# Attention with group norm on eight cores: order of the y low parts and bias products, banks of y, place of the group means

### What is the reference?

```python
xg = x.reshape(b, G, c // G, n)            # G = 8, c = 512, n = 32 * 32
xn = ((xg - mean) * rsqrt(var + EPS)).reshape(b, c, n) * gamma[:, None] + beta[:, None]
q = einsum('oc,bcn->bon', wq, xn) + bq[:, None]
k = einsum('oc,bcn->bon', wk, xn) + bk[:, None]
v = einsum('oc,bcn->bon', wv, xn) + bv[:, None]
attn = softmax(einsum('bci,bcj->bij', q, k) * c ** -0.5, axis=-1)
out = einsum('bcj,bij->bci', v, attn)
out = einsum('oc,bcn->bon', wp, out) + bp[:, None]
return x + out.reshape(b, c, h, w)
```

### What does the change do?

The six banks of the ring begin with bank 0 instead of bank 1, so the first six jobs wait for other leftovers. Both group sums move between the first and the second pass of chunk 1 of the n weights. On VectorE the group steps come ahead of the low parts around them, and the normalised tiles and low part of chunk 3 are interleaved. The low parts of the first four y jobs precede the products for w and the constant; the key bias is cut in two halves placed around the low part of job 4, and its last step and the output bias follow the last low part. ScalarE waits for the output bias only ahead of the fifth score tile.

```diff
--- before.py
+++ after.py
@@ -103,7 +103,7 @@
         side = (bank[0], bank[RING + 1])
 
         def acc(job):
-            return bank[(job + 1) % RING]
+            return bank[job % RING]
 
         vec_loaded = sem("vec_loaded")
         qk_loaded, vp_loaded = ([sem(f"{w}{k}_loaded") for k in range(CT)] for w in ("qk", "vp"))
@@ -237,12 +237,12 @@
             def claim(job):
                 if job >= RING:
                     wait_drained(job - RING)
-                elif job < 3:
-                    pe.wait_ge(m_drained, job + 2)
-                elif job < 5:
-                    pe.wait_ge(n_drained, job - 2)
+                elif job == 0:
+                    pe.wait_ge(side_drained, 2)
+                elif job < CT:
+                    pe.wait_ge(m_drained, job + 1)
                 else:
-                    pe.wait_ge(side_drained, 2)
+                    pe.wait_ge(n_drained, job - CT + 1)
 
             def passes(l_hi, l_lo, r_hi, r_lo):
                 return ((l_hi, r_hi), (l_hi, r_lo), (l_lo, r_hi))
@@ -270,6 +270,9 @@
                 if k < CT - 1:
                     for m in range(3):
                         if m == 1:
+                            if first == VP and k == 1:
+                                group_sum(0, 0)
+                                group_sum(0, 1)
                             pe.wait_ge(lo_ready, k + 1)
                         for t in range(CT):
                             weight_step(banks, first, k, t, m)
@@ -288,8 +291,6 @@
                 weight_chunk(m_banks, QK, k, qk_hi_ready, qk_lo_ready, m_filled)
             for k in range(CT):
                 weight_chunk(n_banks, VP, k, vp_hi_ready, vp_lo_ready, n_filled)
-                if k < 2:
-                    group_sum(0, k)
 
             def image(b, more):
                 first = JOBS * b
@@ -426,9 +427,9 @@
                     act.activation(y_hi[:, c, half(h)], acc(first + n)[:, :], ACT.Identity,
                                    bias=u_col[:, c:c + 1]).then_inc(y_hi_ready, 1)
                 act.wait_ge(r_ready, b + 1)
-                if b == 0:
-                    act.wait_ge(vectors_ready, G_DONE)
                 for n in range(NT):
+                    if b == 0 and n == CT:
+                        act.wait_ge(vectors_ready, G_DONE)
                     scores_in(n)
                 exps(0, 0)
                 exps(0, 1)
@@ -568,23 +569,24 @@
                 step_of_fold(dve.transpose(dst.rearrange("p (b s) -> p b s", s=Q),
                                            total[:, 0:BL].unsqueeze(2).to_broadcast([P, BL, Q])))
 
-            def key_bias(nb):
-
-                for h in range(NH):
-                    for c in range(CT):
-                        if h > 0 and c == 0:
-                            dve.wait_ge(fold_step, steps)
-                        if c == 0:
-                            dve.tensor_scalar(r_part[:, :], x_in[:, c, half(h)], w_col[:, c:c + 1], None,
-                                              ALU.mult).then_inc(r_added, 1)
-                        else:
-                            dve.wait_ge(r_added, NH * CT * nb + CT * h + c)
-                            dve.scalar_tensor_tensor(r_part[:, :], x_in[:, c, half(h)], w_col[:, c:c + 1], r_part[:, :],
-                                                     ALU.mult, ALU.add).then_inc(r_added, 1)
-                    dve.wait_ge(r_added, NH * CT * nb + CT * h + CT)
-                    reduce_quads = over_partitions_of_quads(r_part[:, :], ALU.add, h * BL)
-                    dve.wait_ge(fold_step, steps)
-                    reduce_quads()
+
+            def key_bias_half(nb, h):
+                for c in range(CT):
+                    if h > 0 and c == 0:
+                        dve.wait_ge(fold_step, steps)
+                    if c == 0:
+                        dve.tensor_scalar(r_part[:, :], x_in[:, c, half(h)], w_col[:, c:c + 1], None,
+                                          ALU.mult).then_inc(r_added, 1)
+                    else:
+                        dve.wait_ge(r_added, NH * CT * nb + CT * h + c)
+                        dve.scalar_tensor_tensor(r_part[:, :], x_in[:, c, half(h)], w_col[:, c:c + 1], r_part[:, :],
+                                                 ALU.mult, ALU.add).then_inc(r_added, 1)
+                dve.wait_ge(r_added, NH * CT * nb + CT * h + CT)
+                reduce_quads = over_partitions_of_quads(r_part[:, :], ALU.add, h * BL)
+                dve.wait_ge(fold_step, steps)
+                reduce_quads()
+
+            def key_bias_out():
                 over_quads(ALU.add, NH * BL)
                 for q in range(QUADS):
                     done = dve.tensor_scalar(r_col[q * Q:(q + 1) * Q, :],
@@ -610,29 +612,40 @@
             channel_stats(0, 3)
             channel_means_out(0)
             m_in(1)
+            group_mean_in(0)
             vp_lo(1)
-            group_mean_in(0)
+            group_var_in(0)
             m_in(2)
             vp_lo(2)
-            group_var_in(0)
-            m_in(3)
             scale_shift(0)
             dve.wait_ge(norm_step, NORM_STEPS)
-            for c in DVE_NORMALISES:
-                normalise(c)
+            normalise(DVE_NORMALISES[0])
             vp_lo(3)
-            for c in range(CT):
+            m_in(3)
+            split_xn(0, 0)
+            normalise(DVE_NORMALISES[1])
+            for c in range(1, CT):
                 split_xn(0, c)
             for t in range(CT):
                 n_in(t)
             dve.wait_ge(bias_rows_loaded[1], 16)
             gate(wq_t_loaded, 16)
             weight_times_bias(u_col, wq_t_in, bk_row, range(CT))
-            dve.wait_ge(bias_rows_loaded[0], 16)
-            gate(wk_t_loaded, 16)
-            weight_times_bias(w_col, wk_t_in, bq_row, range(CT))
-            dve.tensor_tensor_reduce(out=bq_row, in0=bq_row, in1=bk_row, scale=1.0, scalar=0.0, op0=ALU.mult,
-                                     op1=ALU.add, accum_out=r_const[:, :]).then_inc(vectors_ready, 1)
+
+            def bias_products():
+                dve.wait_ge(bias_rows_loaded[0], 16)
+                gate(wk_t_loaded, 16)
+                weight_times_bias(w_col, wk_t_in, bq_row, range(CT))
+                dve.tensor_tensor_reduce(out=bq_row, in0=bq_row, in1=bk_row, scale=1.0, scalar=0.0, op0=ALU.mult,
+                                         op1=ALU.add, accum_out=r_const[:, :]).then_inc(vectors_ready, 1)
+                dve.wait_ge(vectors_ready, R_CONST_DONE)
+
+            def output_bias():
+                dve.wait_ge(bias_rows_loaded[2], 16)
+                gate(wp_rows_loaded, 16)
+                weight_times_bias(g_part, wp_rows_in, bv_row, range(CT))
+                dve.wait_ge(vectors_ready, G_PART_DONE)
+                dve.tensor_tensor(g_col[:, :], g_part[:, :], bp, ALU.add).then_inc(vectors_ready, 1)
 
             def image(b, more):
                 first = JOBS * b
@@ -705,17 +718,19 @@
                     dve.scalar_tensor_tensor(x_res[w % RES][:, cols], turned[:, cols], g_col[:, n % CT:n % CT + 1],
                                              x_res[w % RES][:, cols], ALU.add, ALU.add).then_inc(out_ready, 1)
 
+                for n in range(CT):
+                    y_in(n)
                 if b == 0:
-                    dve.wait_ge(vectors_ready, R_CONST_DONE)
-                    key_bias(0)
-                for n in range(YJ):
+                    bias_products()
+                    key_bias_half(0, 0)
+                y_in(CT)
+                if b == 0:
+                    key_bias_half(0, 1)
+                for n in range(CT + 1, YJ):
                     y_in(n)
-                    if b == 0 and n == CT - 1:
-                        dve.wait_ge(bias_rows_loaded[2], 16)
-                        gate(wp_rows_loaded, 16)
-                        weight_times_bias(g_part, wp_rows_in, bv_row, range(CT))
-                        dve.wait_ge(vectors_ready, G_PART_DONE)
-                        dve.tensor_tensor(g_col[:, :], g_part[:, :], bp, ALU.add).then_inc(vectors_ready, 1)
+                if b == 0:
+                    key_bias_out()
+                    output_bias()
                 for t in range(1, NT):
                     take_max(0, t)
                     if more and t % 2 == 1:
@@ -771,7 +786,9 @@
                     if c == 1:
                         output(3)
                 if more:
-                    key_bias(b + 1)
+                    for h in range(NH):
+                        key_bias_half(b + 1, h)
+                    key_bias_out()
                 for n in range(CT, VJ - (0 if more else 1)):
                     output(n)
                 if not more:
```

### What did one profiled run look like?

One profiled execution on the slowest core, in us unless ns is written; L12 is line 12 of the kernel. 1 busy time (PEld: TensorE's weight loads), 2 busy tenths in 40 slices (PEclk: granted clock), 3 DMA queues, 4 the chain that ended last, 5 costly groups with the idle time before them and its releaser, 6 DMA issues.

```text
span 312.2 us, 3351 instructions; the slowest of 8 cores (308.8 to 312.2 us)
## 1 busy us (share of the span) xinstructions
PE 293.9 (94%) x1265; PEld 239.8 (77%) x1265; DVE 215.6 (69%) x415; ACT 108.6 (35%) x159; POOL 2.3 (1%) x7
## 2 busy tenths in 40 slices
PE   6978789399999999999999999999999999999994
PEld 4766568288888888888888888888888888888883
DVE  2487899963468999999699552112699899973132
ACT  2442724012215945560740022222197347400000
POOL 0001000000000000000100000000000000000000
PEclk9997999889999999999999999999999999999998
DMA  6996303450000000000630450000000000016421
GB/s 172 305 337 197 136 36 132 153 185 0 0 0 2 1 1 2 0 0 0 156 116 0 107 164 0 0 2 0 0 0 2 0 1 1 2 41 177 116 72 67
DMA packets 9232, 20.93 MB, mean 67 GB/s; under 512 B 1024, under 2 KB 1280, under 8 KB 9216
## 3 DMA queue, kind: packets, MB, share of 16 engines
q1 hardware_dynamic: 9216, 20.72, 22.3%
HBM read 16.52 MB, written 4.19 MB: 66 GB/s over the span
## 4 chain that ended last, share of the span: by engine, by line
PE 80%; DVE 10%; DMA 4%; ACT 2%; issue 1%; SPq 1%; POOL 0%; DVEq 0%; ACTq 0%; POOLq 0%
PE bank L354 28%; PE bank L329 28%; PE bank L340 14%; PE bank L300 9%; DMA aux<-w_vp 4%; DVE score L541 2%; DVE stats L493 2%; DVE bank L582 1%; ACT xn_hi L385 1%; PE bank L265 1%; DVE at_lo L468 1%; ACT x_in L381 1%; SPq L153 1%; DVE bank L578 0%; DVE n_lo L468 0%
## 5 line engine op out<-in xcount | busy, mean ns | idle before, releaser
L354 PE MATMUL bank<-at_hi,yz_hi 128*128 128x512 f32 x128 | 50.0, 390 | 0.0
L354 PE MATMUL bank<-at_lo,yz_hi 128*128 128x512 f32 x128 | 49.8, 389 | 0.0
L329 PE MATMUL bank<-xn_hi,yz_hi 128*128 128x512 f32 x128 | 49.8, 389 | 0.0
L329 PE MATMUL bank<-xn_lo,yz_hi 128*128 128x512 f32 x128 | 49.8, 389 | 0.0
L329 PE MATMUL bank<-xn_hi,yz_lo 128*128 128x512 f32 x128 | 49.8, 389 | 0.0
L354 PE MATMUL bank<-at_hi,yz_lo 128*128 128x512 f32 x128 | 49.8, 389 | 0.0
L408 ACT ACTIVATE score<-bank,r_col 128x512 f32<-128x512 f32 x32 | 21.9, 686 | 37.4 <-PE bank L329 32.5
L468 DVE TENSOR_TENSOR at_lo<-score,at_hi 128x512 fp32r<-128x512 f32 (+1 forms) x37 | 27.8, 757 | 8.5 <-ACT at_hi L367 8.5
L300 PE MATMUL bank<-xn_hi,m_hi 128*128 128x512 f32 x64 | 25.9, 405 | 6.2 <-DVE yz_lo L643 4.8
L426 ACT ACTIVATE yz_hi<-bank,u_col 128x512 fp32r<-128x512 f32 x16 | 10.9, 690 | 56.5 <-PE bank L300 56.5
L653 DVE TENSOR_TENSOR bank<-score,bank 128x512 f32<-128x512 f32 x24 | 16.6, 694 | 20.1 <-ACT score L408 19.7
(11 more groups left out here) (84 smaller groups left out, 404.5 us busy)
## 6 DMA issues: line engine op xcount, KB each, us to landing
x_in<-x SPq DMA_DIRECT2D x8, 512.0 KB, 9.9
aux<-x SPq DMA_DIRECT2D x16, 256.0 KB, 4.2
out<-aux SPq DMA_DIRECT2D x15, 256.0 KB, 2.7
score<-w_qk SPq DMA_DIRECT2D x4, 512.0 KB, 8.1
aux<-w_vp SPq DMA_DIRECT2D x3, 512.0 KB, 15.4
score<-wq_t SPq DMA_DIRECT2D x1, 1024.0 KB, 12.8
score<-wk_t SPq DMA_DIRECT2D x1, 1024.0 KB, 5.3
score<-wp SPq DMA_DIRECT2D x1, 1024.0 KB, 5.1
```

The costliest lines, as they stand in the source:

```text
L329: last = pe.matmul(acc(first + S0 + n)[:, :], l, r, start=(k == 0 and m == 0), stop=(k == CT - 1 and m == 2))
L354: last = pe.matmul(acc(first + V0 + n)[:, :], l, r, start=(k == 0 and m == 0), stop=(k == NT - 1 and m == 2))
```

### How long did it take before?

| quantity | value |
|---|---|
| time, median of 3 runs | 314.1 us (313.62 to 331.29) |
| the profiled execution's time | 313.99 us |
| its span, slowest core | 312.2 us (all cores 308.8 to 312.2) |
| PE busy | 293.9 us (94%) |
| VectorE (DVE) busy | 215.6 us (69%) |
| ScalarE (ACT) busy | 108.6 us (35%) |
| chain that ended last | PE 80%, DVE 10%, DMA 4%, ACT 2% |
| granted TensorE clock, 20 to 30 us and 60 to 70 us | 0.83 in each |

### What was predicted before the run?

TensorE, busy 94% of the span, was taken to bound the kernel, so an earlier start of the score products counts: 1.4 + 6.4 + 1.8 = 9.6 us off 314.1 gives 304.5 us, range 302 to 307.5.

### Faster or slower?

The edit saved 2.7% of the run time.

| | before | after |
|---|---|---|
| time, median | 313.95 us (4 runs) | 305.5 us (305.09 to 305.93, 4 runs) |
| ratio after to before, 95% interval | | 0.9734 [0.9715, 0.9754] |
| the profiled execution: time, span | 313.99, 312.2 us | 305.09, 303.3 us |
| PE, DVE, ACT busy | 293.9, 215.6, 108.6 us | 293.1, 215.4, 108.5 us |

What follows compares the result with a forecast made beforehand.

Steps and rivals of the forecast that it cites:

- the low parts of y first: Ahead of y job 6: low parts before bias products and key bias remove TensorE's 4.78 us wait and low clock, 6.4 us.
- the low clock's price: In the 24 y matmuls after job 6's wait: 7.15 us instead of 5.6, so the low clock costs 1.6 us more.
- a term of 1.4 us: Ahead of the products of y: banks taken from bank 0 remove the 1.43 us wait for a low part of n.
- 1.8 us predicted: Chunks 1 to 3 of n: earlier second group sum removes chunk 3's 1.93 us wait; counted as 1.8 us.
- three stalls ahead of the scores: TensorE before the score products: waits of 1.43 us (bank), 4.78 us (job 6) and 1.93 us (chunk 3).
- Nothing moved came late: In the scores: last low part near 64 us, key bias near 66, both before their readers; maxima keep pace.
- The scenario in which VectorE would be late for the maxima: First half of scores: late maxima make TensorE wait for the drained bank, giving back nearly all: 312 us; within 2% 0.11.

### Why was the prediction right, and where its terms were off?

305.5 us was measured, 304.5 predicted, in a range of 302 to 307.5.

**Main cause: the low parts of y first.** The products y are made in eight jobs of 12 matmuls, 0 to 7, ahead of the score products. The step said that job 6 waited 4.78 us for VectorE, which had all bias products and the key bias to do before it freed the first y bank, and that the low clock after the wait cost another 1.6 us. It was right: in the kernel after, TensorE no longer stops ahead of job 6, and the last 24 matmuls of y take 5.44 us instead of 7.15. With that order alone the kernel took 307.21 us, a ratio of 0.9801, 6.2 us off 313.95 where 6.4 were predicted; with the order put back in the changed kernel it took 312.89 us, 7.2 us above the changed one. So three quarters or more of the 8.45 us come from this part, and the other two (banks, and the place of the group sums) without it bring 0.4%.

**Where the low clock's price was off.** The 1.6 us came from one core. On the eight cores of the kernel before, the 24 matmuls behind the wait took 6.9 to 8.45 us against 5.45 at the full clock (0.227 us each), so 1.5 to 3.0 us were lost. With the order put back, the core that set the span resumed 2.4 us earlier than before, ran at 0.50 of the clock for longer (8.25 us for the 24 matmuls), and its scores began only 1.3 us earlier (66.47 against 67.74 us). On the average of the eight cores it resumed 1.5 us earlier and the 24 matmuls took 0.2 us more. In the kernel before, each core stood still for 4.78 to 4.81 us, and 6 to 14 of its 24 matmuls then started over 0.3 us apart. The Trainium skill (TensorE: Matmul & The Clock Gate, Part 1: The HAM clock gate) says that one and the same kernel ran 6, 11 or 14 matmuls at the low clock, by the phase of the clock gate at the kernel's start; these traces show such a spread after a pause too, between the cores of one execution.

**The banks: a term of 1.4 us that the slowest cores hardly show beside the third part.** The step added 1.4 us for the wait of job 3 of y for a low part of n, which with the new banks it doesn't need. On the slowest cores' traces that was a double count. The group sums' earlier place brings VectorE's first n low part forward, from 40.47 us in the kernel before

```profile
40.47 2.48 DVE L468 TENSOR_TENSOR n_lo<-bank,n_hi 128x512 fp32r<-128x512 f32 x4
```

to 37.42 us in the kernel after. It takes 0.68 us, and job 3 begins at 38.62 us, when it is done. With the banks put back alone the kernel took 305.88 us (305.03 to 307.68), and in the one profile the scores began at 58.80 us on the slowest core, with the whole change at 58.34 us and, on the other core of the same span, at 58.81 us. Five of the eight cores did wait, 0.66 to 0.98 us, but they had begun y early, and a core that did not wait began the scores at 58.64 us: the wait cost 0.2 us in this execution. In the kernel before, too, only two of the eight cores show this wait, one of them the core that set the span.

The times don't settle it. The ratio with the banks put back is 0.9765 [0.9719, 0.9811] against 0.9734 [0.9715, 0.9754] with the whole change, 1.0 us with an interval of about -0.6 to 2.5 us. With the group sums in their old place the new banks brought 1.2 us (order and banks 0.9763 [0.9739, 0.9786], order alone 0.9801 [0.9784, 0.9818]), near the predicted 1.4. So that the term shrinks beside the third part is read from traces and not shown by the times.

**The group sums: 1.8 us predicted, 1.35 us measured.** TensorE multiplies the n weights in chunks 0 to 3 of three passes. The step put the two tiny matmuls of the group means between the first and the second pass of chunk 1, so that VectorE normalises earlier and the wait of 1.93 us ahead of chunk 3 goes. The second group sum came at 25.13 us (predicted: near 26), the normalisation's scale at 27.93 us, 3.4 us earlier (predicted: some 2), and the wait vanished. With the group sums put back alone the kernel took 306.66 us, against 305.01 us for the changed kernel on the same chip, with ratios to before of 0.9758 [0.9739, 0.9777] and 0.9715 [0.9693, 0.9737]: 1.35 us. From the timelines of PE and of VectorE of the kernel before:

```profile
24.39 0.27 PE L259 MATMUL bank<-sum_hi,group_mean 128*128 128x4 f32 x1 [2.74 <-DVE sum_lo L468]
...
26.13 1.81 PE L265 MATMUL bank<-at_hi,at_lo 128*128 128x512 f32 x4 [0.31 <-DVE at_lo L468]
```

```profile
31.33 0.16 DVE L525 TENSOR_TENSOR x_scale<-rstd,vec 128x4 f32<-128x4 f32 x1 [0.68 <-POOL rstd L222]
```

What was off is the sum. The step itself said that chunk 1's later passes would start about 1 us later; 1.93 less 1 is 0.9 us and not 1.8, and it named nothing that would bring the rest. The prediction also counted three stalls ahead of the scores, where TensorE stands still for 2.74 us more ahead of the first group sum; the change turns this stall into others, of 2.03 us ahead of chunk 1 and 1.11 and 0.55 us inside it. Averages over cores agree with the smaller sum. In the four kernels with the early group sums (the one after in both its profiles, the one with the order and the one with the banks put back) chunk 1's second pass starts at 26.38 us and y at 35.80 us; in the four profiles with the late ones at 25.28 and 36.93 us. So the passes start 1.1 us later, a wait of 2.1 us is gone, and y begins 1.1 us earlier.

The low clock had a part on the core that set the span. TensorE of the changed kernel runs low well into chunk 2 there (stretches of 2 us; us, PE busy with the number of matmuls, PEclk, DMA share, GB/s):

```profile
22.00:24.00 2.00, 2.00 (x6) 0.56 1.00 334
...
26.00:28.00 2.00, 1.74 (x4) 0.50 0.53 189
28.00:30.00 2.00, 2.00 (x6) 0.50 0.06 25
30.00:32.00 2.00, 2.00 (x7) 0.50 0.10 32
32.00:34.00 2.00, 2.00 (x9) 0.88 0.84 309
```

while in the kernel before the clock was back by 30 us:

```profile
26.00:28.00 2.00, 1.87 (x5) 0.61 0.83 296
28.00:30.00 2.00, 2.00 (x7) 0.53 0.37 126
30.00:32.00 2.00, 2.00 (x10) 1.00 0.03 10
```

From chunk 1's second pass at 26.26 us to y at 36.58 the changed kernel needs 10.3 us for 32 matmuls that take 7.3 at 0.227 us each; the kernel before needed 9.5 us from 26.13 to 37.58, without its wait of 1.93 us. On these two cores the second pass began only 0.13 us later, and with the 0.8 us of slower matmuls y began 1.0 us earlier (36.58 against 37.58 us). It is not a general cost of the change: over the 32 cores of the four profiles on each side the stretch took 9.42 us with the early group sums and 9.55 us with the late ones, the second group sum included in the latter.

**Nothing moved came late: right.** The key bias ended at 66.0 us (forecast near 66) and the last low part of y at 64.0 (forecast near 64), both ahead of their readers. The stretch from the first score product to the last matmul was 239.63 us before and 239.62 us after. The scenario in which VectorE would be late for the maxima did not occur: it waits 2.02 us for the tile of the last one.

**Sum.** Predicted: 1.4 + 6.4 + 1.8 = 9.6 us. On the slowest cores' traces the scores began 67.74 - 58.34 = 9.4 us earlier, the spans differ by 8.9 us, since the last matmul is followed by 5.3 us (303.3 - 297.96) where it was 4.8 (312.2 - 307.37), and the median times by 8.45 us. So the total came 1.15 us short of the 9.6 predicted. Averaged over the eight cores of each profile, the scores began 8.8 us earlier with the whole change and 7.4 us earlier with the order alone: the first part brought about 1 us more than its 6.4, and the other two 1.4 us instead of 3.2. That these misses partly cancel is luck.

### What carries over to other kernels?

When one engine both frees the buffers of the bottleneck engine and computes side quantities, put the freeing work first, and move the side work behind it as far as the side work's first reader allows; read the two deadlines from the timeline, as here 52.9 us for the bank (72 matmuls after 36.58 us) and 74.7 us for the key bias (six score jobs of 2.72 us after 58.34 us). When several parts of a change start the same stage earlier, recompute the second wait with the first part in place before adding it. List every wait of the stage, and see that each term follows from its own steps: a wait of 1.93 us that goes while the work behind starts 1 us later gives 0.9 us. And count the low clock behind a removed stall as part of the stall, but as a span over all cores rather than one core's value.

### What did the runs show of the hardware?

The same wait is followed by quite different stretches at half clock. In the kernel before, the eight cores all stood still for 4.78 to 4.81 us, and the 24 matmuls behind it then took 6.9 to 8.45 us, against 5.44 us where the wait was gone. With the order put back, the core that set the span had a pause of 6.06 us and was back at the full clock near 64 us, 5.7 us after it resumed; in the kernel before, the pause was 4.78 us and the full clock was back 3.3 us after the resumption at 60.59 us. Matmuls of 512 columns began 0.43 us apart at a granted clock of 0.50 and 0.227 us apart at 1.00. The Trainium skill (TensorE: Matmul & The Clock Gate, Part 1: The HAM clock gate) gives 426.7 and 215.7 ns for the two; the trace agrees on the first, and on the second the measured 227 ns decides.

All eight cores held a granted clock of 1.00 through the dense matmuls: in the profiled execution of the kernel after it was 1.00 on each core from 70 to 297 us, with TensorE busy for all of these 227 us.
